# Context values kept twice, each copy with zeros in the other row tile's half, in a two-layer attention and expert kernel

## The edit

`vx` becomes a 128 x 2 x 1024 buffer: `vx[:, t]` holds the context values in the 64 partitions of row tile t and zeros in the others. It is zeroed by GpSimd after the issue of the output weights, in place of the zeroing of `pxT`. ScalarE then fills it with four copies of 64 partitions by 512 instead of two of 128 by 512, and waits for the zeroing there. `pxT` becomes a 128 x 128 square for each of two heads, copied in one instruction instead of two. The cross product becomes two products of 128 columns, each with its own weights `vx[:, t]`.

```diff
-    vx = sb("vx", [2 * SC, NG])
+    vx = sb("vx", [2 * SC, TT, NG])
...
-    pxT = sb("pxT", [TT * SC, 2, S])
+    pxT = sb("pxT", [TT * SC, 2, 128])
...
         power(mv[:, :, 1], rstd[:], x_var_ready, 1, x_rstd_ready)
-        nc.gpsimd.memset(pxT[:], 0.0).then_inc(blocks_zeroed, 1)
         keys_or_values_in(1, 0, w_v0_in)
         keys_or_values_in(1, 1, w_v1_in)
         for g in range(1, 4):
             queries_in(g)
         output_in()
+        nc.gpsimd.memset(vx[:], 0.0).then_inc(blocks_zeroed, 1)
         keys_power(0)
...
         def context_values_out(c):
             act.wait_ge(vx_done, c + 1)
-            nc.scalar.activation(vx[:, c * CHUNK:(c + 1) * CHUNK], ps[:, CV_BANKS[c]], ACT.Copy
-                                 ).then_inc(vx_ready, 1)
+            act.wait_ge(blocks_zeroed, 1)
+            for t in range(TT):
+                keys = slice(t * SC, (t + 1) * SC)
+                last = nc.scalar.activation(vx[keys, t, c * CHUNK:(c + 1) * CHUNK], ps[keys, CV_BANKS[c]], ACT.Copy)
+            last.then_inc(vx_ready, 1)
...
             nc.scalar.activation(pT[:, i % 2], ps_pT, ACT.Copy)
-            for t in range(TT):
-                keys, rows = slice(t * SC, (t + 1) * SC), slice(t * 128, (t + 1) * 128)
-                last = nc.scalar.activation(pxT[keys, i % 2, rows], ps_pxT[keys], ACT.Copy)
-            last.then_inc(pT_ready, 1)
+            nc.scalar.activation(pxT[:, i % 2], ps_pxT, ACT.Copy).then_inc(pT_ready, 1)
...
-            if n == 0:
-                act.wait_ge(blocks_zeroed, 1)
...
-            nc.tensor.matmul(ps_o[i][:, 1, :], vx[:, cols], pxT[:, s, :], start=True, stop=True).then_inc(pv_done, 1)
+            for t in range(TT):
+                last = nc.tensor.matmul(ps_o[i][:, 1, t * 128:(t + 1) * 128], vx[:, t, cols], pxT[:, s], start=True,
+                                        stop=True)
+            last.then_inc(pv_done, 1)
```

## What the kernel has to compute

```python
q  = _ln(q, qln_w, qln_b)          # 8 groups x 2 heads of 128
core = _gqa(q, k, v).reshape(b, s, nh * d)
...
kvx = jnp.einsum('bsi,oi->bso', cond, w_kv_x)
kx, vx = jnp.split(kvx, 2, axis=-1)
kx = _ln(kx.reshape(b, sc, g, d), kxln_w, kxln_b)
vx = vx.reshape(b, sc, g, d)
xout = _gqa(qx, kx, vx).reshape(b, s, nh * d)
cat = jnp.concatenate([core, xout], axis=-1)
catq = _div_clamp_fp8(cat, proj_smooth)
return jnp.einsum('bsi,oi->bso', catq, wproj) * (proj_in_scale * proj_w_scale)
```

## Baseline

| what | before |
|---|---|
| time, median of 3 runs (lowest to highest) | 190.06 us (190.03 to 190.21) |
| profiled execution: its time / span of its slowest core | 190.18 us / 188.5 us |
| spans of the 8 cores | 187.1 to 188.5 us |
| PE (TensorE matmul) busy | 168.8 us, 90% |
| DVE (VectorE) busy | 139.7 us, 74% |
| ACT (ScalarE) busy | 114.0 us, 61% |
| POOL (GpSimd) busy | 51.6 us, 27% |
| chain that ended last, by engine | PE 56%, DVE 20%, ACT 13%, issue 6% |

### Profiler output for the unedited kernel

The page is one execution under the profiler, slowest core; times in us unless marked ns, Lnnn a source line. Parts: engine busy times, 40 slices in busy tenths (PEclk is TensorE's granted clock), DMA queues, the critical chain, the costliest instruction groups (busy, mean ns, idle before and its releaser), DMA issues.

```text
span 188.5 us, 3603 instructions; the slowest of 8 cores (187.1 to 188.5 us)
## 1 busy us (share of the span) xinstructions
PE 168.8 (90%) x1130; PEld 147.0 (78%) x1130; DVE 139.7 (74%) x526; ACT 114.0 (61%) x351; POOL 51.6 (27%) x85
## 2 busy tenths in 40 slices
PE   4999957897999999998998987989999999998761
PEld 4999635657999999998997876888999858797550
DVE  1747784787697979999999799467988648368471
ACT  3086327185989998779897997645554543351310
POOL 5810710617456171332626000020042002000500
PEclk9999999999999999999999999999999999999997
DMA  4899999799999604900000000000000000000001
GB/s 126 228 331 319 333 243 163 132 219 273 266 297 297 186 0 145 332 29 0 0 2 3 0 2 3 0 0 0 2 3 0 3 2 0 0 3 0 0 2 56
DMA packets 6201, 18.86 MB, mean 100 GB/s; under 512 B 1757, under 2 KB 3238, under 8 KB 5670
## 3 DMA queue, kind: packets, MB, share of 16 engines
q0 software_dynamic: 2016, 10.75, 21.7%
q1 hardware_dynamic: 4166, 7.88, 14.5%
HBM read 20.46 MB, written 0.26 MB: 110 GB/s over the span
## 4 chain that ended last, share of the span: by engine, by line
PE 56%; DVE 20%; ACT 13%; issue 6%; POOL 2%; DVEq 0%; ACTq 0%; POOLq 0%
PE ps L58 10%; PE ps L1720 7%; PE ps L702 7%; PE ps L1735 4%; ACT a_p L359 4%; PE ps L797 3%; PE ps L824 3%; ACT a_px L361 3%; PE ps L783 2%; PE ps L1764 2%; DVE a_top L603 2%; PE ps L1779 2%; DVE work L595 2%; PE ps L811 2%; DVE a_q_stats L499 2%
## 5 line engine op out<-in xcount | busy, mean ns | idle before, releaser
L58 PE MATMUL ps<-ident 128*128 128x128 f32 x184 | 25.8, 299 | 2.6 <-POOL ident L251 2.6
L58 PEld LDWEIGHTS ps<-ident 128*128 128x128 f32 x184 | 24.7, 214 | 3.1 <-POOL ident L251 2.6
L226 POOL TENSOR_TENSOR a_q_rstd<-a_q_var,minus_half 128x8 f32<-128x8 f32 x8 | 13.3, 1666 | 33.0 <-DVE a_q_var L503 33.0
L359 ACT ACTIVATE a_p<-ps,a_top 128x256 f32<-128x256 f32 x32 | 15.3, 477 | 10.5 <-DVE a_top L604 10.5
L797 PE MATMUL ps<-work 128*128 128x256 f32 x64 | 20.0, 394 | 0.0
L824 PE MATMUL ps<-a_pT,work 128*128 128x256 f32 x64 | 17.5, 396 | 1.7 <-ACT a_pxT L370 1.7
L1122 POOL TENSOR_TENSOR late_rstd<-late_mv,minus_half 128x1 f32<-128x1 f32 x6 | 3.5, 587 | 55.8 <-DVE late_mv L1379 55.8
L1720 PE MATMUL ps<-w_q,xs_parts 128*128 128x256 f32 x100 | 17.0, 295 | 0.3 <-issue 0.3
L702 PE MATMUL ps<-w_q,xs_parts 128*128 128x256 f32 x128 | 17.2, 287 | 0.0
L702 PEld LDWEIGHTS ps<-w_q,xs_parts 128*128 128x128 f32 x128 | 15.9, 191 | 0.1
L603 DVE TENSOR_REDUCE a_top<-ps 128x1 f32<-128x256 f32 x32 | 13.4, 420 | 3.0 <-PE ps L798 2.3
(11 more groups left out here) (237 smaller groups left out, 413.1 us busy)
## 6 DMA issues: line engine op xcount, KB each, us to landing
w_q<-in_w_q POOLq DMA_DIRECT2D x8, 512.0 KB, 10.2
late_up<-in_up SPq DMA_DIRECT2D x1, 2304.0 KB, 13.0
w_q<-in_up POOLq DMA_DIRECT2D x1, 2304.0 KB, 12.2
a_w_kv<-in_w_kv POOLq DMA_DIRECT2D x4, 512.0 KB, 13.1
a_w_kvx<-in_w_kvx SPq DMA_DIRECT2D x4, 512.0 KB, 13.8
a_w_out<-in_w_out POOLq DMA_DIRECT2D x1, 2048.0 KB, 29.7
late_down<-in_down SPq DMA_DIRECT2D x1, 1152.0 KB, 15.3
late_w_kv<-in_a_wkv SPq DMA_DIRECT2D x1, 512.0 KB
```

The costliest lines, as they stand in the source:

```text
L58: nc.tensor.matmul(bank[:, 0:128], ident[:], ident[:], start=True, stop=True)
L226: nc.gpsimd.tensor_tensor(out, var, minus_half[0:rows, 0:columns], ALU.pow).then_inc(ready, 1)
L359: nc.scalar.activation(p[:, s, t], ps_s[:, t, 0:S], ACT.Exp, bias=top[:, s, t, 0:1], accum_out=total[:, s, t, 0:1])
```

## Expected

Head loop, 48 to 120 us: TensorE alone paces until about 71 us, then VectorE and later ScalarE. TensorE +0.15, ScalarE -0.65, setup +0.05 sum to -0.45 us: 189.6 us, range 189.0 to 190.5.

## Timing with the edit

Change in run time: -0.39%.

| | before | after |
|---|---|---|
| time, median of 20 runs | 190.07 us | 189.27 us |
| ratio to before, 95% interval | | 0.9961 (0.9954 to 0.9968) |
| profiled execution: span of the slowest core | 188.5 us | 187.6 us |
| spans of the 8 cores | 187.1 to 188.5 us | 186.3 to 187.6 us |
| ACT busy | 114.0 us | 110.5 us |

The kernel is faster by 0.80 us. The forecast was 189.6 us.

The account below looks back on a forecast made before the run.

Parts of the forecast that it names:

- the 4.5 us saved: ScalarE, head loop: one 128-partition copy replaces two of 64, 0.28 us less a head, little of it on the path.
- the first place: At 105.98 us the maxima are done but the exponential waits behind the queries' copies; merging the copies saves 0.28 us.
- The second place: At 116.74 us TensorE waits for the copy itself; one copy instead of two saves 0.28 us.
- The narrower place: An unlocated spot in the head loop, claimed to save about 0.1 us, counted within the -0.65 us for ScalarE.
- TensorE: Cross product in the head loop: two 128-column products cost 0.46 instead of 0.43 us; over five heads about +0.15 us.
- Setup: Four context-value copies instead of two, about 1.15 us more at 42.03, just absorbed by ScalarE's idle time: 0 to +0.1 us.
- The fourfold memset: Zeroing during setup on GpSimd, claimed to fall into a pause there and cost 0.

## Looking back

### Why the prediction was right in direction and place, and short in size

The main cause: the cross probabilities leave PSUM in one ScalarE copy on 128 partitions instead of two on 64. At head 11 that frees ScalarE 0.43 us sooner for an exponential for which VectorE was already done, at head 14 the one copy reaches the waiting TensorE 0.25 us sooner, and at head 15 0.07. With the two copies put back, and everything else of the change kept, the kernel took 190.02 us, as before (190.07); with the single copy in heads 11, 14 and 15 alone it took 189.31, with it in the thirteen others alone 189.97. The changed kernel took 189.27.

Point by point, the forecast (-0.45 us) against the measured -0.80 us:

- **Where it pays.** The forecast named two places, the exponential that stands behind the queries' copies (the exponential at 106.64 us in the kernel before) and the copy on which TensorE waits at 116.74 us, and said that most of the 4.5 us saved would be worth nothing. Both were right. ScalarE's wait for VectorE's maxima grew from 6.5 to 9.9 us in the head loop.
- **The step that failed: the size of the first place.** It was priced at 0.28 us, the duration of one copy, on the ground that all these copies have the same free size (128 columns) and one of two falls away. But the remaining copy is cheaper as well. Two copies on 64 partitions hold the queue 0.59 us, 0.28 to 0.31 each, because the next instruction starts only when they end. The single one on 128 partitions holds it 0.16 us of its 0.31, since the next instruction starts before it ends. The saving was 0.43 us, and 0.45 at the exponential of head 13 on the median core. Of it 0.39 reached VectorE, which waits for the ends of the exponentials. So this term alone was 0.11 us short in what it passed on, and 0.17 at the exponential. The trace of before had the sign of it: the copy on 128 partitions just ahead of the two lasts 0.63 us and holds the queue 0.47 (104.24 to 104.71), while the two start and end without any overlap (104.71 to 105.30).
- **The second place.** Priced at 0.28, measured 0.25. Here the waiter needs the end of the copy, so the durations count: 0.56 us before, 0.31 after.
- **The narrower place, 0.1 us.** The forecast did not say where. The runs have 0.08 us between the exponentials of heads 14 and 15, from the single copies of heads 12 and 13: the gap was 3.61 us before and is 3.53 after, 3.52 with only the thirteen other copies merged, and 3.62 with none. So the size was about right.
- **The end of the loop, not counted.** The copy of head 15 brings 0.07 us: from the last transposes to the output projection it is 3.45 us on the median core before and 3.38 after, 3.46 with two copies in heads 11, 14 and 15, and 3.39 with two in the thirteen others.
- **TensorE.** Two products of 128 columns instead of one of 256 were forecast at +0.03 us a head, +0.15 in all. They take 0.44 to 0.45 us instead of 0.43, and with the two copies put back the loop was 0.05 us later at head 12 and 0.03 at its end. So this term was 0.10 us too high. The price of 0.23 us a product came from 6.42 us for 56 records, a time that contains the whole of the last record; in the chain of waits the same stretch runs from 10.23 to 16.48, which makes 0.22 us a product.
- **Setup.** Forecast 0 to +0.1, measured 0: from the first transposes to the first exponential of head 1 it is 38.87 us on the median core before and 38.88 after. But the term behind it was mis-sized in the same way: four copies on 64 partitions by 512 were priced at 1.15 us more than two on 128 partitions, and took 1.51 more (41.89 to 44.35, against 42.03 to 42.98). The next copies ended at 46.10 (forecast: near 46.15) on a core where GpSimd's result, the last that TensorE waited for, was there at 46.17: about 0.1 us more and it would have shown. The fourfold memset, 1.87 us on GpSimd at 9.20, fell into a pause.

The sum from the traces: -0.39 at head 13, -0.08 at head 15, -0.25 at the last transposes, -0.07 behind them, +0.05 for the rest of the change: -0.74 us, which is inside the interval of the ratio (-0.61 to -0.87 us); the medians differ by 0.80. Against the -0.45 of the forecast the first place is 0.11 of the difference, TensorE 0.10, the end of the loop 0.07 and the setup 0.05.

Two other explanations fell. That the products or the new order at the start bring the gain: with two copies put back nothing is left of it. And that every further instruction costs its full duration: the copy cut into two of 128 partitions by 64 columns took 189.47 us and held ScalarE 0.21 us, not 0.59. A third fell in the main: that the gain is gathered over many heads. Thirteen of the sixteen copies merged, all but those of heads 11, 14 and 15, gave 189.97 us.

### What to carry to other kernels

Price an instruction by the distance from its start to the start of the next one where the queue is what is late, and by its end where another engine waits for it; the two differed here by 0.43 against 0.25 us for the same edit. Before merging instructions on an engine that is 61% busy, look for the steps in which it starts late although its input is there: here three of sixteen copies were worth nearly the whole gain (189.31 us, against 189.27 with all sixteen), the other thirteen 0.04 to 0.08 us. And count what the next engine sees: of the 0.43 us saved at the starts, 0.39 came through at the ends of the exponentials. When one place is made cheaper by cutting work into pieces of half the partitions elsewhere, check the slack behind it: it was used up here to about 0.1 us (46.10 against 46.17).

### What the runs showed of the hardware that was not expected

ScalarE copies from PSUM on partitions 0 to 63 and 64 to 127 in turn did not overlap with the next instruction. From start to start: two of 64 partitions by 128 columns 0.59 us, one of 128 by 128 0.16 us, two of 128 by 64 0.21 us; four of 64 by 512 took 2.46 us, two of 128 by 512 0.95 us, so 0.61 against 0.48 us each for the same free size. The Trainium skill, ScalarE: Activation LUTs, section What ACT_TABLE_LOAD costs, says, of measurements on tiles of 128 partitions, that back-to-back ACTIVATEs overlap by about 93 ns. The traces agree in kind for copies on 128 partitions, with 0.14 to 0.15 us (0.62 less 0.48 for the copy of 512 columns, 0.31 less 0.16 for that of 128), and show no overlap for those on 64 partitions; here the measurement decides. Few partitions alone do not bring it about. A later copy of the changed kernel, from PSUM and on a single partition, lasts 0.25 us, and the next instruction, which reads no PSUM, starts after 0.16 (timeline):

```profile
158.78 0.25 ACT L1211 ACTIVATE late_inv_row<-ps 1x128 f32<-1x128 f32 x1
158.94 0.71 ACT L1223 ACTIVATE work<-work,late_x_soft 128x512 f32<-128x512 f32 x1
```

Whether it is the partitions that begin at 64, the change from one range to another, or what the next instruction reads wasn't tried.

The cores of one execution differ by up to 1.4 us before any data arrives at TensorE. The same 36 records of products that keep it busy, from 2.56 us on, on two cores of the kernel before (chain of waits):

```profile
2.56 5.80 PE ps L58 x36
8.37 0.44 PE ps L693 x4
```

```profile
2.56 7.23 PE ps L58 x36
9.79 0.44 PE ps L693 x4
```

The granted clock reads 1.00 on both. From 2.5 to 5.0 us both ran 11 of these products' records, from 5.0 to 7.5 us the first core 21 and the second 14; the cause stays open. This offset stays to the end of the span, is there in every kernel, and is larger than the whole effect of the change, so single spans can't be compared: only stretches inside one core, or medians of many runs.
